# Last edge pass of a graph layer: VectorE's one-hot of a turn's first step moved two steps ahead

### Which function is being tuned?

```python
alpha = jnp.einsum('ehc,ehc->eh', q[dst], k_e) / jnp.sqrt(jnp.float32(OUT_CH))
m = jax.ops.segment_max(alpha, dst, num_segments=n)
p = jnp.exp(alpha - m[dst])
s = jax.ops.segment_sum(p, dst, num_segments=n)
w = p / (s[dst] + 1e-16)
out = jax.ops.segment_sum(v_e * w[:, :, None], dst, num_segments=n)
```

### Which lines change?

VectorE's one-hot for step 0 leaves its place ahead of the product of step 0. It is made in the turn before, ahead of the product of step 4 and the waits for it. The first one is made ahead of the first turn, and the last turn, which makes none, is unrolled behind the loop. Its waits are the same: the copied record of its step, and TensorE's sum of step 0 of the turn before, which read the same slot of `hot`.

```diff
+HOT_AT = 4
...
-            def d_body(it):
+            def first_hot(it):
+
+                k = it * SU
+                dve.wait_ge(meta_ready, k + 1)
+                wait(dve, sum_done, k - SU + 1)
+                stt(hot[:, 0], iota[:, :].unsqueeze(1).broadcast_to((T, 2, T)), jb_all[:, bass.ds(k, 1)],
+                    pv[:, 0, :, D + H:D + H + 1].broadcast_to((T, 2, T)), ALU.add, ALU.is_equal).then_inc(hot_dve, 1)
+
+            def d_body(it, last=False):
                 for s in range(SU):
                     k = it * SU + s
+                    if s == HOT_AT and not last:
+                        first_hot(it + 1)
                     dve.wait_ge(meta_ready, k + 1)
-                    if s in BY_DVE:
-                        wait(dve, sum_done, k - SU + 1)
-                        stt(hot[:, s], iota[:, :].unsqueeze(1).broadcast_to((T, 2, T)), jb_all[:, bass.ds(k, 1)],
-                            pv[:, s, :, D + H:D + H + 1].broadcast_to((T, 2, T)), ALU.add, ALU.is_equal).then_inc(hot_dve, 1)
                     dve.wait_ge(v_in[s], it * 16 + 16)
...
+            first_hot(0)
             d_body(0)
             dve.wait_ge(acc_zero, 1)
-            with dve.Fori(1, SI) as it:
+            with dve.Fori(1, SI - 1) as it:
                 d_body(it)
+            d_body(SI - 1, last=True)
```

### Where does the old version spend its time?

How to read it: one execution, slowest core, us unless ns; L and a number is a source line. 1 busy time by engine, 2 the same in 40 slices (tenths; PEclk the granted TensorE clock), 3 DMA queues, 4 the chain that set the end, 5 groups by cost and what they waited for, 6 DMA issues and landing times.

```text
span 3493.6 us, 72193 instructions
## 1 busy us (share of the span) xinstructions
PE 3174.9 (91%) x17312; PEld 2474.6 (71%) x17312; DVE 2786.1 (80%) x5697; ACT 1685.1 (48%) x4460; POOL 1634.2 (47%) x1816
## 2 busy tenths in 40 slices
PE   4998999999999999999998488888779999999999
PEld 3776666666666666666666355555579999999998
DVE  6775888888888988888889899999756666666665
ACT  1222334343344433333434355555457767777776
POOL 2222777777677777777776277777400000000000
PEclk9998899999999999999999699999889999999999
DMA  7345999999999999999998477777500000000000
GB/s 183 117 118 152 255 256 264 262 263 262 255 253 266 263 267 256 262 263 247 261 255 224 137 229 229 225 229 229 156 7 13 12 18 12 13 16 12 17 12 9
DMA packets 521309, 592.11 MB, mean 169 GB/s; under 512 B 188085, under 2 KB 397252, under 8 KB 520976
## 3 DMA queue, kind: packets, MB, share of 16 engines
q1 hardware_dynamic: 310618, 347.52, 34.2%
q0 software_dynamic: 202016, 232.77, 25.4%
q10 hardware_dynamic: 8473, 9.56, 0.9%
HBM read 425.31 MB, written 163.37 MB: 169 GB/s over the span
## 4 chain that ended last, share of the span: by engine, by line
PE 55%; DVE 14%; DMA 9%; issue 9%; SPq 5%; DVEq 3%; POOL 2%; ACT 1%; another core or an unknown queue 1%; ACTq 0%; POOLq 0%
PE psum L712 10%; PE psum L714 10%; PE psum L713 10%; PE psum L930 8%; PE psum L774 4%; PE psum L790 4%; DMA ve_d<-weights 3%; DVE weights L1460 2%; DVE part L1474 2%; PE psum L854 2%; DMA weights<-kv_tab,idx 2%; DVEq L1654 2%; DMA region_r<-kv_tab,idx 2%; POOL weights L642 2%; DVE region_s L1651 1%
## 5 line engine op out<-in xcount | busy, mean ns | idle before, releaser
L642 POOL DMA_INDIRECT weights<-kv_tab,idx x450 | 552.5, 1228 | 250.6 <-issue 162.8
L790 PE MATMUL psum<-region_x,weights 125*125 x1800 | 492.0, 396 | 68.4 <-issue 40.5
L1213 ACT ACTIVATE region_s<-psum,bns 128x250 f32<-128x250 f32 x800 | 402.9, 554 | 285.8 <-PE psum L714 285.8
L774 PE MATMUL psum<-we,weights 64*125 64x256 f32 x1800 | 524.8, 411 | 0.0
L1704 DVE TENSOR_TENSOR parts_h<-region_s,parts_h 128x500 fp32r<-128x500 f32 x400 | 269.8, 679 | 310.6 <-ACT parts_h L1217 283.2
L930 PE MATMUL psum<-region_s 125*125 125x264 f32 x1800 | 451.3, 400 | 70.9 <-DVE region_s L1651 70.9
L1093 ACT ACTIVATE weights<-psum,region_s 125x250 f32<-125x250 f32 x450 | 211.3, 469 | 594.9 <-PE psum L782 317.3
L930 PEld LDWEIGHTS psum<-region_s 125*125 125x125 f32 x1800 | 304.0, 187 | 218.1 <-DVE region_x L1640 69.4
L790 PEld LDWEIGHTS psum<-region_x,weights 125*125 125x125 f32 x1800 | 325.6, 192 | 170.5 <-issue 129.6
L774 PEld LDWEIGHTS psum<-we,weights 64*125 64x125 f32 x1800 | 299.7, 187 | 182.9 <-issue 154.4
L642 POOL DMA_INDIRECT kv_more<-kv_tab,idx x300 | 369.3, 1231 | 110.8 <-issue 83.2
(11 more groups left out here) (249 smaller groups left out, 7485.9 us busy)
## 6 DMA issues: line engine op xcount, KB each, us to landing
region_s<-ve_d SPq DMA_DIRECT2D x450, 256.0 KB, 3.0
ve_d<-weights SPq DMA_DIRECT2D x225, 256.0 KB
ve_d<-kv_more SPq DMA_DIRECT2D x150, 256.0 KB
weights<-in_attr_t SPq DMA_DIRECT2D x450, 62.5 KB
ve_d<-region_r SPq DMA_DIRECT2D x75, 256.0 KB
kv_tab<-region_s SPq DMA_DIRECT2D x50, 224.0 KB
region_s<-ab_d SPq DMA_DIRECT2D x450, 1.0 KB
weights<-kv_tab,idx POOLq DMA_INDIRECT x450
```

What stands on the lines that cost most here:

```text
L642: nc.gpsimd.indirect_dma_start(kg[r][0:T, w, :], None, kv_tab, bass.IndirectOffsetOnAxis(idx[:, r, w:w + 1], 0)).then_inc(gathered[r], 16)
L774: last = mm(psum[0:T, s % 2, w * D:(w + 1) * D], att_b[:, s % RP, w * T:(w + 1) * T], we[:, :], start=True, stop=True)
L790: last = mm(psum[0:T, 2 + s % 2, w * D:(w + 1) * D], hott[:, s % RA, w * T:(w + 1) * T], q_all[:, bass.ds(j, 1), :].rearrange("p o d -> p ...
L1213: last = fn(fh[:, layer, o, :], psum[:, bk + e % 2, o * BN:(o + 1) * BN], ACT.Relu, bias=bns[:, layer, 1, col:col + 1], scale=bns[:, layer ...
```

### How long did it take before?

| what | value |
|---|---|
| time, median of 3 runs | 3479.37 us (3468.14 to 3493.67) |
| the profiled execution's time | 3496.55 us |
| its span | 3493.6 us, 72193 instructions |
| TensorE matmul busy | 3174.9 us, 91% |
| VectorE busy | 2786.1 us, 80% |
| ScalarE busy | 1685.1 us, 48% |
| GpSimd busy | 1634.2 us, 47% |
| mean granted TensorE clock | 0.967 |

### What did the forecast say?

The prediction took VectorE to set the pace of the last edge pass. Gain at the head and cost at step 4 cancel, and the wait for ScalarE's record adds 10 us, giving 3490 us, range 3465 to 3518.

### What happened to the run time?

The kernel now needs 0.52% more time.

The changed kernel takes 3493.11 us (median of 20 runs, 3484.71 to 3503.32); the kernel before took 3474.68 us (median of 20 runs). The ratio is 1.0052, 95% interval 1.0040 to 1.0063: some 18 us slower. The two profiled executions go the other way, 3496.55 us before and 3490.80 us after: in the one before, the last edge pass began 26.7 us later (first product at 1988.46 against 1961.78 us), behind stages that the change leaves as they were.

A forecast was written before the change was run, and what follows sets the result against it.

The forecast's parts named there:

- VectorE sets the pace; the change removes no work.: Last edge pass: VectorE paces its 75 turns at about 7.0 us each, and the change takes no work away.
- The load of registers waits for the product of step 0: Turn's head: register load seems to wait for the product; product, load and add come 0.49 us earlier, cancelling the cost.
- The one-hot costs 0.49 us at step 4.: Between the add of step 3 and product of step 4, where VectorE has no gap: the one-hot adds 0.49 us.
- The one-hot may wait for ScalarE's record in every second turn: At step 4: waits some 0.5 us for ScalarE's copy in half the turns, at most 20 us in all, 10 taken.
- The strongest way to slower: Head keeps its length; one-hot's 0.49 and copy's 0.26 us cost 56 us, 3535 us; slower by over 1%: chance 0.16.
- The sum.: Last edge pass: gain and cost at head and step 4 cancel, the wait for the record adds 10 us, giving 3490 us.

### Why the time came out inside the range while a main step of the prediction was wrong

The main cause of the 18 us: in the kernel before, VectorE made the one-hot at the head of a turn (from the last add of one turn to the first of the next), in time that it had to spend in any case while its sequencer went through the loop's branch and the load of six registers. There it cost 0.23 us a turn. At step 4 VectorE has no such time and it costs 0.39 us. A wait for the record that ScalarE copies adds 0.10 us. So 0.39 + 0.10 - 0.23 = 0.26 us a turn, 19 us in 74 turns. The trace shows 19.6 us more in this pass, the medians 18.4 us.

- *VectorE sets the pace; the change removes no work.* Right. Busy time of VectorE is 2786.1 us before and 2784.0 us after, and the products of steps that nothing disturbs are 0.942 us apart in both kernels.
- *The load of registers waits for the product of step 0, so a product that comes 0.49 us sooner shortens the head by as much, and gain and cost cancel.* Wrong, and it is the step that failed. The load takes 0.82 or 1.41 us in turns that alternate, in both kernels, and goes on after the product has ended (2208.01 against 2207.22 in one head). From its end to the next add are 0.33 us in every looped turn, and from its start 1.44 us on the mean, whether the product started 0.16 us after the load, as in one head before, or 0.11 us ahead of it, as after the change. The head got shorter only by the time in which the sequencer issues the one-hot with its waits: the add of step 5 to the load fell from 0.754 to 0.525 us, 0.23 us. With a second one-hot put back at the head, and the one at step 4 kept, the head was 2.195 us again, as before (2.193). The end at 2210.89 that the prediction read from the chain was a cut, not the end of the load: the chain had moved on to the product's record there, and the load itself ran to 2211.45. Of the 0.6 us that it put between load and add, 0.56 us were the rest of the load. The Trainium skill, "Perfetto Trace Analysis", section "Sequencer Loop", says that the sequencer pushes engine instructions into a queue for the engine and starts to execute control instructions itself. The trace agrees, with a load that starts 0.11 us behind the product's start and ends 0.79 us behind its end. The Trainium skill, "Runtime: NRT & Kernel Launch", section "Instruction fetch mechanics", gives some 200 ns a register for the `TENSOR_LOAD` of the runtime's preamble; from that page's figure the estimate for six is 1.2 us. The trace has 0.82 and 1.41 us, below it and above it.
- *The one-hot costs 0.49 us at step 4.* Too large: it costs 0.39 us where it does not wait, both with ScalarE's load of registers left out of the loop, so that the record comes early (1.332 less 0.942), and with a second one-hot at the head (1.335). The 0.49 us came from one head, where the one-hot's record had 0.57 us; in the head of the turn before it was 0.48 us, and from the one-hot's start to the product's were 0.40 us (2203.11 to 2203.51).
- *The one-hot may wait for ScalarE's record in every second turn, 0.13 us a turn, at most 0.26.* The mechanism was right, the size near: 1.428 less 1.332 is 0.10 us a turn, 7 us in all. The wait was seen in every second turn (1.522 and 1.332 us from product 3 to product 4). With ScalarE's load of registers left out, the record came earlier, the one-hot waited for nothing, and the turn was still 0.18 us longer (7.082 us) than with the same load left out and the one-hot at the head (6.905 us).
- *The strongest way to slower: the time between load and add is tied to the loop's turn and not to the product, the head keeps its length, and the loss is 56 us.* It had the right cause in part. The load does not hang on the product, but 0.23 of 0.49 us came back all the same.
- *The sum.* It forecast 0.13 us a turn and 3490 us; 0.26 us a turn and 3493.11 us came. The time lies in the range because the gain at the head was put too high by 0.26 us and the cost at step 4, with its wait, by 0.13 us, so that half of the error was taken back. That is luck, and so is part of the nearness of 3490 to 3493.11 us: the forecast was a loss of some 10 us on the 3479.37 us of three runs, and 20 runs of the kernel before gave 3474.68 us.

With the one-hot ahead of step 5's product instead, 3477.03 us, the loss nearly went (ratio 1.0010, 0.9998 to 1.0022). This kernel has the unrolled last turn too, so the longer code is not the cause. VectorE's sequencer stops until the add of step 4 is done and comes to the load 1.01 us later. At step 4 the one-hot runs ahead of that add and delays the load by all of its time; at step 5 it runs behind it, beside the sequencer's way to the load, which started 0.213 us after the last add's start in place of 0.525. In the half of the turns in which this one-hot did not wait, it cost 0.39 us and the head fell by 0.61; in the other half it waited for ScalarE's record, cost 0.65 us and gave back 0.45. So it won 0.22 us a turn where the record was there, and lost 0.20 where it was late. This is read from the traces; neither a kernel without the sequencer's wait nor one with the one-hot at step 5 and an early record was tried. Where the pass stands with neither load was only partly answered: without VectorE's and ScalarE's load the idle time ahead of the adds was zero with the one-hot in either place, but then the one-hot waited in both, so that pair does not price the place.

### What carries over to other kernels?

Ahead of moving work from one place of an engine to another, ask what the engine would do in the old place without it: beside a register load and a loop's branch the one-hot cost only its issue time (0.23 us here), and moved to a stretch without gaps it cost its full time there (0.39 us). Read a long sequencer instruction by its own records, not by its piece of the chain, which is cut where another record takes over. To see how much work can hide beside the sequencer, look for the last wait at which it stops, and for the instruction whose end it waits for: here engine work behind that instruction was covered, and work ahead of it was not.

### What of the hardware was not expected

A load of six registers from the on-chip buffer holds the sequencer for 0.82 us in one turn and 1.41 us in the next, strictly in turn, on VectorE in every kernel that keeps it. ScalarE's load of six registers alternates likewise, 0.76 and 1.34 us. Why was not looked into. Of the 6.91 us of a turn before the change, the head from the last add of a turn to the first of the next took 2.19 us, where steps elsewhere are 0.94 us apart.
